# Second pass of layer 1 begun with 16 of 24 maxima units done, first group's maxima bounced in halves, second norm's statistics derived

### What is the reference?

```python
xn = _layernorm(x)
# attention of layer 1
q = (xn @ Wq + bq).reshape(B, T, 16, 8)
kv_latent = gelu(xn @ Wkd + bkd, approximate=False)
lat = kv_latent[..., :L] + kv_latent[..., L:]
kv = lat @ Wku + bku                     # k and v
attn = einsum('bqhd,bkhd->bhqk', q, k) / sqrt(8)
attn = softmax(where(causal, attn, -inf))
s = einsum('bhqk,bkhd->bqhd', attn, v).reshape(B, T, C) @ Wo + bo
# experts of layer 1
eid = argmax(xn @ centroids.T)
mu, var = mean(xn), mean((xn - mu) ** 2)
xln = (xn - mu) * rsqrt(var + EPS) * ln_g[eid] + ln_b[eid]
ffn = relu(xln @ w1[eid] + b1[eid]) @ w2[eid] + b2[eid]
g = silu(xn + sigmoid(sum(xn * centroids[eid])) * ffn)
x = x + s * g
```

### What does the change do?

For the first group the units are sorted so that the eight two-head units (queries 0 to 511, half 0) come first. Their maxima are split and transposed on their own (after unit 9), stored and loaded as half 0; those of queries 512 to 1023 follow after unit 25, and are waited for at step 4. `units_before` gives 16 at step 0, then four more a step, and 48 at step 8 as before. The 16 scatters of GpSimd move from two before step 0 and two a step to four a step in steps 4 to 7. Where the second norm's variance was taken from `xn` by `bn_stats`, it is now var * rstd * rstd of the first, and its mean is taken as zero.

```diff
+    UNITS0 = sorted(UNITS, key=lambda v: -v[1])
+    HALF0 = sum(1 for v in UNITS0 if v[1] == 2)
+    LEAD = 2
...
     def units_before(n):
 
-        return min(NG * NU, NU + 5 + 3 * n, AHEAD + 2 * n)
+        return min(NG * NU, 2 * HALF0 + 4 * n, AHEAD + 2 * n)
...
-        mparts = sb("mparts", [P, 3, GH, BT], bf16)
-        mrows = sb("mrows", [3 * GH * BT, P], bf16)
+        mparts = sb("mparts", [P, 2, 3, GH, BT // 2], bf16)
+        mrows = sb("mrows", [3 * GH * BT // 2, 2, P], bf16)
...
+            def store_m(g, hs):
+                sp.wait_ge(sm["s_mte"], m_count(g, hs[0]) + 1)
+                sp.dma_start(m_scr[g, hs[0]:hs[-1] + 1].rearrange("h r q -> r h q"), mrows[:, hs[0]:hs[-1] + 1, :]).then_inc(sm["s_mscr"], 16)
+                sp.wait_ge(sm["s_mscr"], 16 * (m_count(g, hs[0]) + 1))
+                for h in hs:
+                    sp.dma_start(stack(0, g)[KQ:KM, :, 512 * h:512 * h + 512],
+                                 m_scr[g, h].rearrange("(a j t) q -> a j (t q)", a=3, j=GH)).then_inc(sm["s_mrow"], 16)
...
-            store_m(0)
+            store_m(0, [0])
+            store_m(0, [1])
             sp.wait_ge(sm["s_pos"], 16 * NT)
...
-            pool.wait_ge(sm["s_te"], 7)
-            pool.wait_ge(sm["s_xn"], 3 * NT)
-            pool.wait_ge(sm["s_xs0"], 32)
 
             def sort_tile(t):
+                if t == 0:
+                    pool.wait_ge(sm["s_te"], 7)
+                    pool.wait_ge(sm["s_xn"], 3 * NT)
+                    pool.wait_ge(sm["s_xs0"], 32)
...
-            for t in range(2):
-                sort_tile(t)
...
-                for t in range(2 * n + 2, 2 * n + 4) if 2 * n + 2 < NT else ():
+                for t in range(4 * n - 16, 4 * n - 12) if 4 <= n < 4 + NT // 4 else ():
                     sort_tile(t)
...
                 if n % NSTEP == 0 and j == 0:
-                    pe.wait_ge(sm["s_mrow"], 16 * (g + 1))
+                    pe.wait_ge(sm["s_mrow"], 16 * (2 * g + (2 if g else 1)))
+                if n == 4 and j == 0:
+                    pe.wait_ge(sm["s_mrow"], 32)
...
-            for u in range(NU):
+            def unit_and_rest(u):
                 unit(u)
...
+                if u == HALF0 - 1 + LEAD:
+                    turn_m(0, [0])
+                if u == NU - 1 + LEAD:
+                    turn_m(0, [1])
+
+            for u in range(units_before(0)):
+                unit_and_rest(u)
...
-            def experts_stats(b):
-
-                for t in range(b * BT, b * BT + BT):
-                    dve.wait_ge(sm["s_xn"], NT + t + 1)
-                    nc.vector.bn_stats(stats[:, t, :], xn[:, t, :]).then_inc(sm["s_st"], 1)
-                ln_var(2, range(b * BT, b * BT + BT), 0 if b == B - 1 else None)
+            def experts_stats():
+
+                dve.wait_ge(sm["s_rstd"], 20)
+                nc.vector.tensor_tensor(newt[:, :], mv[:, :, 1], rstd[:, :], ALU.mult).then_inc(sm["s_lnb"], 1)
+                dve.wait_ge(sm["s_lnb"], 1)
+                nc.vector.tensor_tensor(newt[:, :], newt[:, :], rstd[:, :], ALU.mult).then_inc(sm["s_lnb"], 1)
+                dve.wait_ge(sm["s_lnb"], 2)
+                nc.vector.tensor_scalar(var_e[:, :], newt[:, :], EPS, None, ALU.add).then_inc(sm["s_ve"], 1)
...
+                if g == 0 and u == HALF0 - 1:
+                    split_m(0, [0])
                 if u % NU == NU - 1:
-                    split_m(g)
+                    split_m(g, halves(g)[-1])
...
+                if u == HALF0 - 1 + LEAD:
+                    rows_m(0, [0])
+                if u == NU - 1 + LEAD:
+                    rows_m(0, [1])
+                if u < 2 * NU:
+                    sort_stage(u - AFF0 - 11)
...
-                nc.scalar.activation(s_sb[:, t, :], xn[:, t, :], ACT.Identity, bias=nbias[:, t:t + 1],
-                                     scale=rstd[:, t:t + 1]).then_inc(sm["s_xn"], 1)
+                nc.scalar.activation(s_sb[:, t, :], xn[:, t, :], ACT.Copy, scale=rstd[:, t:t + 1]).then_inc(sm["s_xn"], 1)
```

More of the change, by code:

```diff
@@ L87, in build @@
         k_scr = nc.dram_tensor("k_scr", [B, 3, NG // B, DH, GH * S], bf16, kind="Internal").ap()
-        m_scr = nc.dram_tensor("m_scr", [NG, 3 * GH * BT, P], bf16, kind="Internal").ap()
+        m_scr = nc.dram_tensor("m_scr", [NG, 2, 3 * GH * BT // 2, P], bf16, kind="Internal").ap()
         xs_rows = nc.dram_tensor("xs_rows", [NSORT * P, D], fp32, kind="Internal").ap()
@@ L287, in sel_count, with units_of, halves, m_count @@
             return sum(1 for m in range(n + 1) if STEPS[m % NSTEP][2] == STEPS[m % NSTEP][1] * P)
+        def units_of(u):
+            return (UNITS if u // NU else UNITS0)[u % NU]
+        def halves(g):
+            return [[0], [1]] if g == 0 else [[0, 1]]
+        def m_count(g, h):
+            return h if g == 0 else g + 1
         def ends(n):
@@ L438, in _ @@
                 if (n + 4) % NSTEP == 0 and g < NG:
-                    store_m(g)
+                    store_m(g, [0, 1])
                 if n % NSTEP == 0 and n // NSTEP + 2 < NG and n:
@@ L831, in unit @@
                 g = u // NU
-                j, heads, qt = UNITS[u % NU]
+                j, heads, qt = units_of(u)
                 if u % NU == 0:
@@ L853, in unit, with turn_m @@
                 last.then_inc(sm["s_u"], 1)
[L855 to L858, removed]
+            def turn_m(g, hs):
+                pe.wait_ge(sm["s_msp"], 5 * m_count(g, hs[0]) + 5)
+                if g == 0 and hs[0] == 0:
+                    pe.wait_ge(sm["s_v1e"], NC)
+                if g == 0 and hs[0]:
+                    pe.wait_ge(sm["s_mte"], 1)
+                for h in hs:
+                    last = nc.tensor.transpose(pH[:, :].bitcast(bf16)[0:3 * GH * BT // 2, P * h:P * h + P],
+                                               mparts[:, h, :, :, :].rearrange("p a j t -> p (a j t)"), identb[:, :])
+                last.then_inc(sm["s_mt"], 1)
             def score(n, j):
@@ L925, in turn_heads @@
                     pe.wait_ge(sm["s_fce"], NSORT)
-                    pe.wait_ge(sm["s_mte"], NG)
+                    pe.wait_ge(sm["s_mte"], NG + 1)
                 for t in range(4):
@@ L947, in _ @@
                     count_earlier()
-            turn_m(0)
-            for u in range(NU, units_before(0)):
-                unit(u)
+                if u == HALF0 - 1 + LEAD:
[4 more added lines that the diff above has]
+                unit_and_rest(u)
             pe.wait_ge(sm["s_rkc"], 1)
@@ L970, in _ @@
                         wait_ffn(pe, ffn_count(n))
-                    turn_m((n + 4) // NSTEP)
+                    turn_m((n + 4) // NSTEP, [0, 1])
                 if not last_step:
@@ L977, in _ @@
                 if sub >= 0:
-                    pe.wait_ge(sm["s_mte"], min(NG, 1 + (n + 4) // NSTEP))
+                    pe.wait_ge(sm["s_mte"], min(NG, 1 + (n + 4) // NSTEP) + 1)
                     ffn(j, sub)
@@ L1336, in _ @@
             ln_apply(range(BT, NT), x_sb, xn)
-            experts_stats(0)
-            experts_stats(1)
+            experts_stats()
             def unit(u):
                 g = u // NU
-                j, heads, qt = UNITS[u % NU]
+                j, heads, qt = units_of(u)
                 dve.wait_ge(sm["s_u"], u + 1)
                 if u % NU == 0 and g:
-                    dve.wait_ge(sm["s_msp"], 5 * g)
+                    dve.wait_ge(sm["s_msp"], 5 * g + 5)
                 keys = (qt + 1) * P
@@ L1353, in unit @@
                                             AX.X, ALU.max, negate=True).then_inc(sm["s_um"], 1)
+                if g == 0 and u == HALF0 - 1:
+                    split_m(0, [0])
                 if u % NU == NU - 1:
-                    split_m(g)
-            def split_m(g):
-                dve.wait_ge(sm["s_um"], NU * (g + 1))
-                if g:
[L1360 to L1375, removed]
+                    split_m(g, halves(g)[-1])
+            def split_m(g, hs):
+                k = m_count(g, hs[0])
+                dve.wait_ge(sm["s_um"], NU * g + (HALF0 if k == 0 else NU))
+                if k:
+                    dve.wait_ge(sm["s_mt"], k)
+                t4 = slice(4 * hs[0], 4 * hs[-1] + 4)
+                m = negm[:, :, t4].rearrange("p j (h t) -> p h j t", t=4)
+                rest = negr[:, :, t4].rearrange("p j (h t) -> p h j t", t=4)
+                part = [mparts[:, hs[0]:hs[-1] + 1, a, :, :] for a in range(3)]
+                nc.vector.tensor_copy(part[0], m).then_inc(sm["s_msp"], 1)
+                dve.wait_ge(sm["s_msp"], 5 * k + 1)
+                nc.vector.tensor_tensor(rest, m, part[0], ALU.subtract).then_inc(sm["s_msp"], 1)
+                dve.wait_ge(sm["s_msp"], 5 * k + 2)
+                nc.vector.tensor_copy(part[1], rest).then_inc(sm["s_msp"], 1)
+                dve.wait_ge(sm["s_msp"], 5 * k + 3)
+                nc.vector.tensor_tensor(rest, rest, part[1], ALU.subtract).then_inc(sm["s_msp"], 1)
+                dve.wait_ge(sm["s_msp"], 5 * k + 4)
```

(17 more changed lines are left out.)

### What did one profiled run look like?

The page is one execution under the profiler, slowest core; times in us unless marked ns, Lnnn a source line. Parts: engine busy times, 40 slices in busy tenths (PEclk is TensorE's granted clock), DMA queues, the critical chain, the costliest instruction groups (busy, mean ns, idle before and its releaser), DMA issues. The chain is left out here.

```text
span 627.4 us, 10205 instructions
## 1 busy us (share of the span) xinstructions
PE 514.5 (82%) x3574; PEld 283.2 (45%) x3574; DVE 407.0 (65%) x864; ACT 318.9 (51%) x623; POOL 163.9 (26%) x181
## 2 busy tenths in 40 slices
PE   4988899499930435976879999999999999999782
PEld 2556677244420212642333545555455555554321
DVE  6689743156635791689557787778777787774215
ACT  2533455245521453440355665666766557666653
POOL 2000025645751360010461102012021120211743
PEclk9999999989975657555597999999999999999987
DMA  4991699477339922211010201102011020000112
GB/s 121 249 146 14 173 286 227 129 197 167 36 29 280 294 100 89 86 80 73 25 43 21 84 17 45 63 13 84 23 41 69 13 77 26 16 10 8 35 30 71
DMA packets 100438, 56.34 MB, mean 90 GB/s; under 512 B 29938, under 2 KB 95756, under 8 KB 99212
## 3 DMA queue, kind: packets, MB, share of 16 engines
q1 hardware_dynamic: 95140, 50.45, 30.5%
q0 software_dynamic: 5248, 5.25, 4.7%
HBM read 40.38 MB, written 15.27 MB: 89 GB/s over the span
## 5 line engine op out<-in xcount | busy, mean ns | idle before, releaser
L1659 ACT ACTIVATE qk_mem<-pT 128x512 f32<-128x512 f32 (+3 forms) x320 | 147.8, 493 | 120.6 <-PE pT L873 112.8
L1352 DVE TENSOR_REDUCE negm<-pS 128x1 f32<-128x640 f32 (+3 forms) x128 | 128.8, 1019 | 28.3 <-PE pS L851 26.4
L848 PE MATMUL pS<-w1r 72*128 72x512 bf16 (+3 forms) x384 | 110.4, 365 | 10.2 <-DMA w1r<-k_scr 6.7
L873 PE MATMUL pT<-w1r 75*128 75x512 bf16 (+3 forms) x320 | 103.7, 340 | 7.3 <-ACT qk_mem L1659 2.3
L556 POOL TENSOR_SCALAR_AFFINE_SELECT qk_mem<-qk_mem 128x512 f32<-128x512 f32 x64 | 42.3, 661 | 231.5 <-ACT qk_mem L1659 201.4
L888 PE MATMUL pM<-qk_mem,xnT 128*32 128x512 f32 (+3 forms) x768 | 85.3, 516 | 6.1 <-ACT qk_mem L1659 2.5
L1348 DVE TENSOR_REDUCE negm<-pS 128x2 f32<-128x256 f32 (+1 forms) x64 | 52.3, 817 | 16.4 <-PE pS L851 16.3
L851 PE MATMUL pS<-causal,identb 128*128 128x128 bf16 x256 | 58.7, 238 | 0.0
L848 PEld LDWEIGHTS pS<-w1r 72*128 72x128 bf16 x384 | 38.8, 108 | 30.2 <-DMA w1r<-k_scr 7.6
L873 PEld LDWEIGHTS pT<-w1r 75*128 75x128 bf16 x320 | 32.6, 104 | 41.3 <-ACT qk_mem L1659 22.9
L493 POOL DMA_INDIRECT mem<-xn_rows,g_idx x24 | 23.0, 958 | 95.4 <-DVE s_idx L1215 83.9
(11 more groups left out here) (281 smaller groups left out, 824.2 us busy)
## 6 DMA issues: line engine op xcount, KB each, us to landing
w1r<-in_L_ffn_W_dram SPq DMA_DIRECT2D x24, 512.0 KB, 5.8
w1r<-q_scr SPq DMA_DIRECT2D x24, 192.0 KB
w1r<-k_scr SPq DMA_DIRECT2D x24, 192.0 KB
acc_rows<-mem SPq DMA_DIRECT2D x4, 1024.0 KB, 9.4
w1r<-acc_rows SPq DMA_DIRECT2D x16, 256.0 KB, 5.3
w2s<-in_L_ffn_W_dram SPq DMA_DIRECT2D x4, 768.0 KB, 12.7
mem<-in_L_ffn_w_dram SPq DMA_DIRECT2D x1, 2048.0 KB, 10.1
mem<-in_L_ffn_w_dram SPq DMA_DIRECT2D x8, 256.0 KB, 7.0
```

The costliest lines, as they stand in the source:

```text
L848: last = nc.tensor.matmul(pS[:, u % 2, at:at + w], stack(0, g)[0:KQ, h, qt * P:qt * P + P], stack(1, g)[0:KQ, h, k0:k0 + w], start=True, s ...
L873: nc.tensor.matmul(bank, stack(1, g)[0:KM, j, kt * P:kt * P + P], stack(0, g)[0:KM, j, q0:q0 + cols], start=True, stop=True).then_inc(sm[" ...
L1352: nc.vector.tensor_reduce(negm[:, j, qt:qt + 1], pS[:, u % 2, 0:keys], AX.X, ALU.max, negate=True).then_inc(sm["s_um"], 1)
L1659: nc.scalar.activation(pr1[:, n % 2, j, 0:cols], pT[:, j % 2, 0:cols], ACT.Exp, scale=SC1).then_inc(sm["s_e1"], 1)
```

### How fast was the old version?

| | us |
|---|---|
| median of 3 runs | 632.96 |
| the profiled execution's own time | 629.54 |
| its span | 627.4 |
| TensorE busy | 514.5 (82%) |
| VectorE busy | 407.0 (65%) |
| ScalarE busy | 318.9 (51%) |
| GpSimd busy | 163.9 (26%) |

### What was expected?

Steps 4 to 7 were priced by VectorE's units; steps 0 to 7 summed to 14 + 12 + 19.6 = 45.6 us, starting step 8 4 us earlier. With 1 us from the clock: 628.0 us, range 622.5 to 632.0.

### Did it help?

The kernel now needs 3.8% more time.

The kernel with the change takes 658.14 us against 633.52 us (medians): the ratio is 1.0375, 95% interval 1.0337 to 1.0414, which is 24.6 us slower. The profiled execution took 653.82 us, its span is 652.1 us. The forecast was 628.0 us.

A forecast was written before the change was run, and what follows sets the result against it.

The forecast's parts named there:

- step 0 of the second pass would begin at about 282 us: Start of the second pass: it may start after unit 15, at about 282 us; its first score stood at 299.21 us.
- should hide: Before step 0: half bounce (4.0 us store to load's issue, 2.5 us to first score) starts after unit 9, costing no wait.
- fit into steps 4 to 7: GpSimd in steps 4 to 7: its sixteen scatters, now together, find room there, as these steps have no diagonal blocks.
- The sum for steps 0 to 7, 45.6 us: Steps 0 to 7, with 32 units instead of 19: 14 + 12 + 19.6 us, so step 8 begins at 327.6 us.
- four of the steps: Steps 4 to 7: four units with gaps 4.2 us on VectorE, scores and weighing 0.7 us, 4.9 us a step.
- the named danger: Mixed steps: clock stays at half, 6.5 us each, step 8 at 334 us, kernel 636 us; slower overall given 0.09.
- the clock would rise sooner: Granted clock, 0.50 until 300 us and 1.00 from 315 us: may rise sooner as TensorE is loaded sooner, gaining 1 us.
- The derived statistics of the second norm: Second norm: the dropped norm statistics end ahead of a wait for the stack and give nothing.
- complementary in busy time: From 285 to 300 us VectorE is busier, from 300 to 330 us TensorE; the two phases want to be overlapped.

### Why was the prediction wrong?

The prediction said 628.0 us, 5 us faster, because step 0 of the second pass would begin at about 282 us instead of 299 us. The change measured 658.14 us against 633.52 us, 24.6 us slower.

- **The step that failed: the bounce of the first half's maxima (stored to memory, loaded back into the query stack) "should hide" behind the remaining units.** It was priced at 4.0 us for the store and 2.5 us for the load, as measured before, where the store is issued at 292.75 us. The change issues it at 274.58 us, in the same queue behind twelve stack loads of 192 KB that move 78 GB/s until 297 us. The kernel before issues those loads at the same place too, the last at 272.36 us, and they move until 296 us, so the wait could have been read from its trace. The store landed after 24.0 us. TensorE waited 19.1 us for it, and from 285 to 300 us no compute engine worked at all. That is the main cause: with the first half's bounce issued ahead of those loads and the second half's ahead of the last six, and nothing else changed, the ratio to the kernel before fell from 1.0375 to 1.0085, which gives back about 18 of the 24.6 us; the load was then issued 1.4 us after the store. On ScalarE's queue, with the loads still running, the store landed in 5.1 us. Even the 4.0 us held the tail of the loads. The duration of a DMA had been carried over from a place where its queue was nearly empty to one where it was full.
- **Why the wait cost so much.** The second pass of the kernel before also began only at 299 us, and the change's began at 301 us. But there 13 units of the first pass were done meanwhile. The change put them behind the wait, into steps 0 to 7: it hardly moved the end of the wait, and emptied it.
- **That GpSimd's sixteen scatters, now together, "fit into steps 4 to 7"** was a count of GpSimd's time only, and it does fit: sixteen scatters at 1.27 us, no mask between. But VectorE and ScalarE stood for up to 6.8 and 5.8 us until they were through, at waits that were for TensorE by the program. Moving the scatters alone, in the kernel before, cost 10.4 us. This step failed too. This cost and the bounce's do not simply add up: with the bounce ahead and the scatters bunched the kernel is only 4.2 us above the kernel before. What passes the delay from GpSimd to the others stays open.
- **The sum for steps 0 to 7, 45.6 us, was too small.** With the bounce ahead and the scatters left out, 18.7 us were gained at the start, as forecast (17 us), but from the first score of step 0 to that of step 8 it took 53.0 us (286.67 to 339.64 us), 6.6 us a step. The first exponential and step 8's mask were 55.6 us apart; with the same 13 units ahead of step 0, also without scatters, it was 37.3 us. So the 13 units cost 18.3 us, 1.4 us each, all that the start gained. I had worked four of the steps out from VectorE's reductions at full clock (4.9 us each). The granted clock stayed at 0.50 to 0.64, TensorE was busy for 93% of 60 us, and by the trace it was the bound from 300 us on; no run changed the clock alone. This was the named danger, the clock at half in the mixed steps, "each then takes 6.5 us", and it came true in size. It did not make the 24.6 us.
- **That the clock would rise sooner, as TensorE is loaded sooner, for 1 us more**: it did not. With the bounce ahead of the loads and step 0 at 284.6 us the clock was still 0.50 in each stretch from 285 to 330 us, though TensorE was busy for 14.3 of the first 15.
- **The derived statistics of the second norm** were said to give nothing, being ahead of a wait for the stack. They were not tried alone. With 29 units ahead of the second pass again, and the halves, the derived statistics and the bunched scatters kept, the kernel took 649.12 us (ratio 1.0256), 1.0% above the kernel before with bunched scatters only, so halves and statistics together gave nothing there. The trace agrees: VectorE's idle time before its first unit grew from 14.0 to 17.2 us, a wait for TensorE, and GpSimd's `memset` that follows the affinities starts at 274.5 us against 273.3 us.

So of the 3.75% that the change lost, 2.9 (about 18 us) are the queued bounce. The rest, 0.85% or 5 us, is what is left when the bunched scatters (10.9 us, against 7 us spread as before) meet an early start that pays for its moved units and no more.

The page "DMA: Bandwidth & Descriptors" of the Trainium skill, section "Queues, rings and completion order", says that each DMA engine takes the descriptors of one ring in order and goes round between the queues at the granularity of packets. By that rule a small store behind large loads waits for them in their own queue, and from another queue only takes turns. The traces agree: 24.0 us in the one case, 5.1 us in the other. The same page, under "Rules for kernel authors", says that a leading zero-stride broadcast of c copies confines a DMA to at most c engines; the query stack is loaded through such a broadcast of three and the key stack has three parts, and the DMA share of 0.19 while they load agrees with three of sixteen.

### What carries over to other kernels?

Before a DMA is moved forward, look at what stands in its queue at the new place and until when: its landing time belongs to the place, not to the transfer. Work that is taken from in front of a wait must not be moved until the wait is known to be gone. And two phases that look complementary in busy time (VectorE-bound, then TensorE-bound) need not overlap with profit: here the 13 moved units cost 1.4 us each at a granted clock of 0.50 to 0.64, and their reductions alone take about 1 us. The moved work is best priced at the low clock as well, on the engine that will be the bound there.

### What did the runs show of the hardware?

- A 12 KB store landed in 24.0 us behind 2.3 MB of loads in its own queue, in 5.1 us from another queue beside the same loads, and its load was released 1.4 us after its issue with the queue free. Its issue held SyncE for 2.75 us in the first case and 0.32 us in the last.
- Sixteen indirect scatters of 128 rows, issued every 1.27 us, held up VectorE and ScalarE: longest waits of 6.8 to 10.2 us on VectorE and 5.1 to 7.8 us on ScalarE in the five kernels that had them bunched, VectorE's ending 2 to 3.5 us after the last scatter's issue. Moving them together, with nothing else changed, cost 10.4 us. They are absent where the scatters are left out, and small (2.3 and 0.5 us) in the kernel before, where only the last eight follow each other without a gap. What passes them this delay is not settled. The loading of instructions does not show beside it: from 338 to 346 us in the kernel after, the DMA view has no packet of the instruction queues, only these:

```profile
q0 software_dynamic: 160, 0.33, 11.9%
q1 hardware_dynamic: 138, 0.06, 2.8%
```

- The granted clock did not follow TensorE's busy share in the mixed steps: 0.50 from 315 to 330 us at 14.1 of 15 us busy (bounce ahead, no scatters), and 1.00 over the same stretch of the kernel before at 11.3 of 15 us. Nor did it follow the order of the work alone: the kernel before without scatters had 0.50 over that stretch at 14.5 of 15 us.
